# Two-layer cross-attention on one core: mask rows in one transfer on ScalarE's queue, normalisation and key projections placed elsewhere in the plan

## The edit

The mask rows of a layer come in one transfer, to four partitions at a stride of 32, in place of four transfers. For all but the first batch ScalarE issues it, behind the last group's exponentials of the unit ahead of the one that needs it; SyncE did so at places of its own order. The token "ln" comes ahead of a round where it followed one, and GpSimd takes its part of it ahead of the group's additions. In layer 1's last column tile "z" comes at the start of a group, and rounds follow the key projection by a "V" or "Q1". The order before the first unit, the first five units and two of the last ones are planned anew.

```diff
@@ -74,7 +74,7 @@
 
 
 OPEN = ["spread", "R", "max", "sum"]
-START = [V(j, 0) for j in range(J - 2)] + [K(0, 0), K(1, 0), "R", "R", K(2, 0), "R", V(10, 0), "R", V(11, 0), "R", "R", K(3, 0)]
+START = [V(j, 0) for j in range(6)] + [K(0, 0), K(1, 0), K(2, 0)] + [x for j in range(6, J) for x in (V(j, 0), "R")] + [K(3, 0)]
 
 
 def group(*tokens):
@@ -89,13 +89,14 @@
 def first_units():
 
     return [((0, 0, 0), plain(("spread", K(4, 0), "R"), g1=(K(5, 0), "R"), g5=("R", K(6, 0)))),
-            ((0, 1, 0), plain(g2=(K(7, 0), "R"), g4=(K(8, 0), "R"))),
-            ((0, 2, 0), plain(("spread", "max", K(9, 0), "sum", "R"), g1=(K(10, 0), "R"), g3=(K(11, 0), "R"))),
-            ((0, 3, 0), [["max", "sum"] + ["split"] * 2, group("split", "split", "q0", "spread"), group(K(0, 1), "R", "split", "split"),
-                         group(V(0, 1), "R", "split", "split"), group(K(1, 1), "R", "split", "split", V(1, 1), "R"),
-                         group("split", "split", V(2, 1), K(2, 1), "R", V(3, 1), "R")]),
+            ((0, 1, 0), plain(g1=("R", K(7, 0)), g3=("R", K(8, 0)))),
+            ((0, 2, 0), plain(("spread", "max", K(9, 0), "sum", "R"), g1=(K(10, 0), "R"), g3=("R", K(11, 0)), g4=("R", "split", "split"),
+                              g5=("R", "split", "split", "q0"))),
+            ((0, 3, 0), plain(("spread", "max", "sum", K(0, 1), "split"), g1=("R", "split", V(0, 1), "split"), g2=("R", "split", K(1, 1), V(1, 1)),
+                              g3=("R", "split", V(2, 1), "split"), g4=("R", "split", "split", K(2, 1)), g5=("R", V(3, 1), "R"))),
             ((0, 0, 1), [["max", "sum", V(4, 1)], group(V(5, 1), ("out", 0, 0)), group(V(6, 1), "ln", V(7, 1)),
-                         group("z", V(8, 1), "Q1", "spread", V(9, 1), "R"), group(V(10, 1), "R", V(11, 1), "R"), group("R", K(3, 1), "R", "R")])]
+                         group("z", V(8, 1), "Q1"), group("spread", V(9, 1), "R", V(10, 1), "R"),
+                         group("R", V(11, 1), "R", K(3, 1), "R", "R")])]
 
 
 def turn_of(b):
@@ -107,8 +108,8 @@
             ((0, 2, c), plain(g5=("R", K(11, c)))),
             ((1, 2, b), plain(g2=("R", "split"), g4=("R", "split"), g5=("R", ("out", 1, b - 1)) if b else ("R",))),
             ((0, 3, c), plain(g1=("R", "split"), g2=("R", "split", "q0"), g3=("R", "split"), g4=(V(0, d), "R", "split"), g5=("R", K(0, d)))),
-            ((1, 3, b), plain(OPEN + ["split"], g1=(V(1, d), "R", "split", "split", ("out", 0, c)), g2=(K(1, d), "R", "split", "ln"),
-                              g3=(V(2, d), "R", "split", "split", "z"), g4=(K(2, d), "R", "Q1"), g5=("R", V(3, d)))),
+            ((1, 3, b), plain(OPEN + ["split"], g1=(V(1, d), "R", "split", ("out", 0, c)), g2=(K(1, d), "ln", V(2, d), "R", "split", "split"),
+                              g3=("z", "R", "split", "split"), g4=(K(2, d), "Q1", "R"), g5=("R", V(3, d)))),
             ((0, 0, d), plain(OPEN + [V(4, d)], g1=(V(5, d), "R"), g2=(V(6, d), "R", V(7, d)), g3=(V(8, d), "R"),
                               g4=(V(9, d), "R", V(10, d)), g5=("R", V(11, d), K(3, d))))]
 
@@ -117,8 +118,8 @@
 
     c = b + 1
     rest = [((0, 3, c), plain(g5=("R", ("out", 1, b - 1)))),
-            ((1, 2, b), plain(g3=("R", ("out", 0, c)), g4=("R", "ln"))),
-            ((1, 3, b), [["max", "sum", "z"], group("Q1"), group("spread"), group("R", "R"), group("R", "R"), group("R", "R")]),
+            ((1, 2, b), plain(g2=("R", ("out", 0, c)), g3=("ln", "R"), g4=("z", "R"))),
+            ((1, 3, b), [["max", "Q1", "sum", "spread"], group("R"), group("R"), group("R"), group("R"), group("R", "R")]),
             ((1, 0, c), plain(g5=("R", ("out", 1, b)))), ((1, 1, c), plain()), ((1, 2, c), plain()),
             ((1, 3, c), [["max", "sum"]] + [group()] * (G - 1))]
     head = turn_of(b)[:4]
@@ -388,6 +389,12 @@
 
         SUMS, NUMER, RATIO = (slice(n * PW, (n + 1) * PW) for n in range(3))
 
+        def load_masks(eng, layer, b):
+
+            dst = max_keys[1 + layer:P:CG, :].bitcast(F32)
+            src = mask_dram[layer, b * J:(b + 1) * J, :].rearrange("j p -> (j p)").partition_broadcast(PAIRS)
+            eng.dma_start(dst, src).then_inc(s_maskw[layer], 16)
+
         block = stack.enter_context(nc.Block())
 
         @block.sync
@@ -422,12 +429,6 @@
 
                 sp.dma_start(bias_row[:, layer, :], bias_dram[layer, b * J:(b + 1) * J, :].rearrange("j p -> (j p)").partition_broadcast(PW)).then_inc(s_bias[layer], 16)
 
-            def load_masks(layer, b):
-
-                for q in range(PAIRS):
-                    dst = max_keys[q * CG + 1 + layer:q * CG + 2 + layer, :].bitcast(F32).rearrange("l (j p) -> l j p", j=J)
-                    sp.dma_start(dst, mask_dram[layer:layer + 1, b * J:(b + 1) * J, :]).then_inc(s_maskw[layer], 16)
-
             def load_vals1(ct, b):
 
                 sp.dma_start(a_part(ct), ctx[b].rearrange("(p j) d -> p j d", j=J)[:, :, ct * P:(ct + 1) * P]).then_inc(s_vals1[ct % 2], 16)
@@ -494,8 +495,8 @@
             sp.wait_ge(s_biasout, 64)
             load_bias(0, 0)
             sp.wait_ge(s_fill, FILLS)
-            load_masks(0, 0)
-            load_masks(1, 0)
+            for layer in range(2):
+                load_masks(sp, layer, 0)
 
             behind_job(("Q", KT - 1))
             load_wo(Wo0T)
@@ -529,8 +530,6 @@
             load_bias(0, 1)
             keep(1, 0)
             keep(1, 1)
-            behind_scores(AT[0, 3, 0])
-            load_masks(0, 1)
             keep(1, 2)
             behind_job(("out", 0, 0))
             load_wo(Wq1T)
@@ -579,8 +578,6 @@
                     sp.wait_ge(s_out, 16 * b)
                     load_x(c)
                 keep(d, 0)
-                behind_scores(AT[0, 3, c])
-                load_masks(0, d)
                 behind_maxima(AT[1, 3, b])
                 load_bias(1, c)
                 keep(d, 1)
@@ -593,7 +590,6 @@
                 behind_job(("Q1", c))
                 load_wo(Wo1T)
                 behind_scores(AT[1, 3, b])
-                load_masks(1, c)
                 load_mem_lo(0, c)
                 load_mem_hi(1, c)
                 behind_weights(AT[1, 3, b])
@@ -627,8 +623,6 @@
             load_x1(b)
             behind_job(("Q1", b + 1))
             load_wo(Wo1T)
-            behind_scores(AT[1, 3, b])
-            load_masks(1, b + 1)
             behind_weights(AT[1, 3, b])
             load_vals1(1, b + 1)
             behind_weights(AT[1, 0, b + 1])
@@ -740,7 +734,7 @@
                             pe.wait_ge(s_blk, 2 * u + 2)
                         if m == 3 and j == 0:
                             for one, batch in MASKS_IN.get(u, ()):
-                                pe.wait_ge(s_maskw[one], (batch + 1) * PAIRS * 16)
+                                pe.wait_ge(s_maskw[one], (batch + 1) * 16)
                             pe.wait_ge(s_free_dve, banks.freed(("turn", u)))
                         for h in range(RG):
                             mm = pe.matmul(sc_ps[(n + h) % SC][0:TP, jj * WH:(jj + 1) * WH], x[rows_of(h), :], y[rows_of(h), :],
@@ -934,6 +928,9 @@
                             else:
                                 act.wait_ge(s_job, banks.done(("sum", u - 1)))
                         nc.scalar.activation(tile_of(n).rearrange("p j c -> p (j c)"), sc_ps[n % SC][0:TP, 0:W], ACT.Exp).then_inc(s_exp, 1)
+                    if g == G - 1:
+                        for one, batch in MASKS_IN.get(u + 1, ()):
+                            load_masks(act, one, batch)
                     for x in AFTER[u][g]:
                         if x == "split":
                             split_hi(pieces // PIECES + 1, pieces % PIECES)
@@ -1182,23 +1179,23 @@
 
             for u in range(NU):
                 for g in range(G):
-                    if g == 0 and u and "spread" not in AFTER[u][0]:
+                    if g == 0 and u and AFTER[u][0][0] != "spread":
                         for h in range(RG):
                             add_up(u - 1, G - 1 - TAIL, h)
+                    if "ln" in AFTER[u][g]:
+                        b = banks.batch(u)
+                        for n in range(2):
+                            pool.wait_ge(s_var, 2 * b + n + 1)
+                            nc.gpsimd.tensor_tensor(rstd[:, n, :], vpe[:, n, :], minus_half[:, :], ALU.pow).then_inc(s_rstd, 1)
                     for x in AFTER[u][g]:
                         if x == "spread":
                             spread_queries(u + 1)
-                            if g == 0 and u:
+                            if g == 0 and u and AFTER[u][0][0] == "spread":
                                 for h in range(RG):
                                     add_up(u - 1, G - 1 - TAIL, h)
                         elif x == "weigh" and 1 <= g < G - 1 - TAIL:
                             for h in range(RG):
                                 add_up(u, g, h)
-                        elif x == "ln":
-                            b = banks.batch(u)
-                            for n in range(2):
```

(2 more changed lines are left out.)

## The program it belongs to

```python
def layer0(x, ctx, mask):                     # projected keys and values
    Q, K, V = heads(x @ Wq.T + bq), heads(ctx @ Wk.T + bk), heads(ctx @ Wv.T + bv)
    scores = where(mask, einsum('bhld,bhvd->bhlv', Q, K) / sqrt(16), -inf)
    o = einsum('bhlv,bhvd->bhld', softmax(scores), V)
    return layernorm(x + merge(o) @ Wo.T + bo) * ln_g + ln_b
def layer1(x, ctx, mask):                     # the context itself is keys and values
    z = layernorm(x) * gamma + beta
    Q, K, V = heads(z @ Wq1.T), heads(ctx), heads(ctx)
    ...                                       # the same attention
    return x + merge(o) @ Wout.T
out = layer1(layer0(x, ctx_4096, mask0), ctx_4096, mask1)
```

## The kernel as it stood

| | before |
|---|---|
| median of three runs | 1652.51 us (1651.44 to 1656.67) |
| profiled execution, its own time | 1652.7 us |
| its span | 1650.7 us |
| granted TensorE clock over the span | 0.961 |
| TensorE busy | 1538.4 us, 93% |
| VectorE busy | 890.5 us, 54% |
| ScalarE busy | 586.9 us, 36% |
| GpSimd busy | 677.5 us, 41% |
| chain that ended last | PE 82%, DVE 8%, DMA 3%, issue 3% |

### One profiled run, no edit

How to read it: one execution, slowest core, us unless ns; L and a number is a source line. 1 busy time by engine, 2 the same in 40 slices (tenths; PEclk the granted TensorE clock), 3 DMA queues, 4 the chain that set the end, 5 groups by cost and what they waited for, 6 DMA issues and landing times.

```text
span 1650.7 us, 42362 instructions
## 1 busy us (share of the span) xinstructions
PE 1538.4 (93%) x17920; PEld 1162.6 (70%) x17920; DVE 890.5 (54%) x2276; ACT 586.9 (36%) x1194; POOL 677.5 (41%) x662
## 2 busy tenths in 40 slices
PE   7898899998999899997999989999899998999797
PEld 4676677766777577875777667776677766776565
DVE  4254445764367534675356742567436764466363
ACT  3134224442344323442234423344234442344133
POOL 1143124652355323562245523455235632346254
PEclk9998999999999999998999989999999999999698
DMA  8754231445135451344413534144501554022210
GB/s 306 283 162 135 102 132 58 135 170 190 53 101 170 152 213 39 115 144 169 170 58 109 181 131 158 58 136 159 200 11 63 177 183 139 15 83 70 85 45 23
DMA packets 117288, 209.63 MB, mean 127 GB/s; under 512 B 9724, under 2 KB 90492, under 8 KB 116508
## 3 DMA queue, kind: packets, MB, share of 16 engines
q1 hardware_dynamic: 117100, 206.94, 37.0%
HBM read 153.96 MB, written 76.57 MB: 140 GB/s over the span
## 4 chain that ended last, share of the span: by engine, by line
PE 82%; DVE 8%; DMA 3%; issue 3%; SPq 1%; ACT 1%; POOL 1%; POOLq 0%; ACTq 0%; DVEq 0%
PE sc_ps L746 20%; PE job_ps L669 16%; PE job_ps L682 15%; PE pv_ps L767 11%; PE max_ps L706 9%; PE job_ps L782 4%; PE job_ps L793 4%; DVE max_ps L977 3%; PE job_ps L810 2%; DVE xt_lo L964 2%; DMA out_dram<-resid 1%; DMA max_keys<-mask_rows 1%; DVE norm L1079 1%; SPq L429 1%; ACT key_hi L876 1%
## 5 line engine op out<-in xcount | busy, mean ns | idle before, releaser
L977 DVE CUSTOM_DVE_ANT_0 max_ps<-max_ps,bias_row 112x500 f32<-112x500 f32 x768 | 506.5, 700 | 457.0 <-PE max_ps L706 456.9
L936 ACT ACTIVATE probs<-sc_ps 125x448 f32<-125x448 f32 x768 | 380.4, 542 | 515.4 <-PE sc_ps L746 490.9
L1181 POOL TENSOR_TENSOR acc<-acc,probs 125x448 f32<-125x448 f32 x384 | 440.3, 1172 | 162.6 <-ACT probs L936 162.6
L1181 POOL TENSOR_TENSOR acc<-probs 125x448 f32<-125x448 f32 x128 | 147.2, 1171 | 461.3 <-ACT probs L936 461.3
L746 PE MATMUL sc_ps<-max_rows,max_keys 64*125 64x224 f32 x1536 | 240.7, 278 | 14.1 <-DMA max_keys<-mask_rows 12.8
L767 PE MATMUL pv_ps<-probs,vals 125*32 125x112 f32 x6144 | 234.1, 271 | 0.5 <-ACT probs L936 0.5
L746 PEld LDWEIGHTS sc_ps<-max_rows,max_keys 64*125 64x125 f32 x1536 | 185.5, 194 | 19.8 <-DMA max_keys<-mask_rows 14.3
L767 PEld LDWEIGHTS pv_ps<-probs,vals 125*32 125x32 f32 x6144 | 138.3, 111 | 46.2 <-issue 3.5
L669 PE MATMUL job_ps<-xt_hi,wk_hi 128*128 128x500 f32 x384 | 161.8, 421 | 4.7 <-DVE xt_lo L964 4.7
L682 PE MATMUL job_ps<-wv_hi,xt_hi 128*125 128x512 f32 x384 | 161.6, 421 | 2.1 <-issue 1.1
L876 ACT ACTIVATE key_hi<-job_ps,cols 128x500 fp32r<-128x500 f32 x96 | 65.0, 678 | 258.8 <-PE job_ps L669 186.5
(11 more groups left out here) (92 smaller groups left out, 2430.9 us busy)
## 6 DMA issues: line engine op xcount, KB each, us to landing
vals<-in_ctx_dram SPq DMA_DIRECT2D x32, 750.0 KB
context_turned<-in_ctxT_dram SPq DMA_DIRECT2D x7, 3000.0 KB, 19.6
mem_hi<-context_hi SPq DMA_DIRECT2D x28, 750.0 KB, 6.4
xt_lo<-context_turned SPq DMA_DIRECT2D x21, 1000.0 KB, 5.3
context_hi<-xt_hi SPq DMA_DIRECT2D x21, 1000.0 KB, 4.5
context_lo<-xt_lo SPq DMA_DIRECT2D x21, 1000.0 KB, 7.2
mem_lo<-context_lo SPq DMA_DIRECT2D x27, 750.0 KB, 4.4
wo<-in_Wo0T_dram SPq DMA_DIRECT2D x8, 1024.0 KB, 7.0
```

Of the source, the lines that this page charges most:

```text
L936: nc.scalar.activation(tile_of(n).rearrange("p j c -> p (j c)"), sc_ps[n % SC][0:TP, 0:W], ACT.Exp).then_inc(s_exp, 1)
L977: nc.vector.tensor_tensor_reduce(out=bank, in0=bank, in1=bias_row[:, layer, c * CW:(c + 1) * CW], scale=1.0, scalar=FLOOR, op0=ALU.add, op ...
L1181: nc.gpsimd.tensor_tensor(acc[0:TP, h, :], first, probs[0:TP, n % RING * W:(n % RING + 1) * W], ALU.add).then_inc(s_acc, 1)
```

## Timing with the edit

The kernel now needs 2.3% less time.

The changed kernel takes 1616.36 us (median of four runs, 1614.49 to 1617.81) beside 1652.8 us for the kernel before, run beside it (four runs, 1651.44 to 1656.67): a ratio of 0.9769, 95% interval 0.9744 to 0.9794. The profiled execution took 1616.43 us with a span of 1614.6 us, 36.1 us under the span before. VectorE's busy time rose from 890.5 to 905.5 us.

A forecast was written before the change was run, and what follows sets the result against it. The prediction took TensorE, busy 93% of the span, to set the time; gains of 30 + 12 + 9 + 9 + 8 + 10 = 78 us, less a fifth, gave 62 us, so 1590 us, range 1570 to 1622.

The forecast's parts named there:

- The normalisation's 30 us: In six turns, normalisation placed directly behind the residual's addition ends before TensorE reaches the transposes; all 30 us of waiting go.
- a fifth of its 78 us: Held back from the summed gains, since a turn taken out of one place may wait at another; leaves 62 us.
- The clock behind the wait, 12 us: Behind the transposes' wait the clock was 0.58 for 6 us; counted as 2 us gained per turn, 12 us together.
- The mask rows, 9 us: TensorE's 12.8 us wait for mask rows shrinks to 4 us with ScalarE's queue free of context stores: 9 us gained.
- rows late behind the context stores: Strongest way to slower: 14 later mask transfers about 5 us late, ScalarE stands while issuing; 1668 us, chance of slower 0.04.
- Keys one group ahead, 9 us: Keys projected a group early, other work before the round that reads them: 9 of 12.3 us of waits gained.
- First and last units, 8 and 10 us: First: row maxima and split waits, 8 us. Last: wait before a turn and slow clock, less 4 us at transposes, 10 net.

## Afterwards

### Why the change gained 36 us, and not 62

The main cause of the gain lies in the six turns, the stretches between the layer 1 queries of one batch and the next, which went from 1157.3 to 1121.4 us: the normalisation fills a gap of 5 us in which VectorE stood idle, and the mask rows, in one transfer on ScalarE's queue, arrive in time. With the normalisation alone put back the kernel took 1636.95 us, and with the mask transfers alone put back 1632.57 us, beside 1616.36 us with the whole change. The forecast was 1590 us with a range of 1570 to 1622 us; the range held the time, the likeliest case was 26 us too low. That it was not further off is in part luck, for the terms missed both ways: the masks were worth more than was forecast, the normalisation, the clock and the first and last units less. Point by point:

- **The normalisation's 30 us.** The forecast took away all of the 30.2 us that the transposes had waited. That wait did go: the last step ended at 1139.6 us, and TensorE came at 1140.6 us. This is also the step that failed: the forecast counted the wait as gained in full, and looked at the transposes and not at the next thing on TensorE that needs VectorE. The change keeps a round and two splits in front of the key projection and puts the normalisation ahead of two more; the key projection then waits for the last split, 4.3 us a turn, 25.5 us in six turns where none was before. The forecast had held back a fifth of its 78 us, 16 us, for waits that come up elsewhere, and that was less.
- **Why the new wait is so long.** In one turn, between the residual's addition at 1131.7 us and the end of the last split at 1147.7 us, VectorE has hardly a gap. Some of its instructions take longer beside GpSimd's additions: the last step of the normalisation took 2.47 us in that turn, and two splits 3.11 us, where with those additions cut to 16 of 448 columns they took 0.54 and 1.29 us; the wait fell to 2.3 us a turn and the kernel took 1593.42 us. In one turn of the trace before the normalisation's last step took 2.42 us as well, but the two splits behind it only 1.25 us: GpSimd's additions of the next group now fall on the splits. The Trainium skill, "SBUF — State Buffer", section "Who interferes with whom", says that a VectorE instruction with two SBUF inputs contends with a GpSimd one that reads SBUF, and that `tensor_scalar` can too in some forms. The trace agrees: the slowed instructions are a `tensor_tensor` with two SBUF inputs (the splits) and a `tensor_scalar` (the normalisation's last step), while a row maximum, which reads a PSUM bank and one SBUF tile, took 0.71 us beside an addition and 0.72 us without.
- **The clock behind the wait, 12 us.** The forecast added what the lower clock behind the transposes had cost. The stretch at 0.58 there is gone, but one at 0.56 follows the new wait: the twelve matmuls of the key projection take 4.98 us there beside about 2.9 us elsewhere. In the turns TensorE's busy time still fell by 11.4 us, from 1099.3 to 1087.9 us, but little of it belongs to the normalisation: with it put back the busy time was 1089.8 us, 1.9 us more, and with the mask transfers put back 1093.7 us, 5.8 us more (one trace each).
- **The mask rows, 9 us.** This was too low: their wait fell from 12.8 to 1.2 us, and putting the old transfers back costs 16.2 us, 4.6 us more than the 11.6 us of the wait itself. The forecast counted a lower clock behind the normalisation's wait and none behind this one; with the old transfers TensorE's busy time in the turns is 5.8 us longer, and in one turn the clock behind the wait was 0.72 where it was 1.00 with the change. In one turn before, SyncE took 4.06 us to issue the four transfers, behind two context stores; ScalarE's one issue took 0.50 us. The forecast's worry, rows late behind the context stores, did not come true: in one turn they were asked for at 1115.5 us, and TensorE waited 0.5 us for them before it went on at 1121.6 us. The Trainium skill, "DMA: Bandwidth & Descriptors", section "Issuing engines are not separate DMA queues", says that issuing from several engines saves only the issuing engine's time, "usually small relative to the DMA itself". In this trace the issuing time was no small thing: of the 7.7 us from the first issue to the use of the rows four issues took 4.06 us, and with one issue of 0.50 us it was 6.2 us. No run here moves the same four transfers to another queue, so what the queue alone saves is not shown.
- **Keys one group ahead, 9 us.** The 12.3 us of waits for keys are gone. With the old places put back in the six turns the kernel took 1620.15 us, 3.8 us more; but the kernel before took 1645.85 us on that chip, and relative to it the difference would be about 9 us: the times don't settle this term. In the trace of that kernel 9.2 us of waits for keys were back, yet five of the six turns were within 0.4 us of those of the changed kernel. That speaks for the smaller value: where VectorE's chain sets the pace, a TensorE that comes earlier waits longer further on.
- **First and last units, 8 and 10 us.** With their old plan put back the kernel took 1620.54 us, 4.2 us more, or about 10 us relative to the kernel before on that chip. By stages of its trace the last units are worth 4.2 us and the first ones 1.5 us. The new last units lose the wait of 8.1 us in front of the turning of the row maxima and get 6.9 us in front of the transposes, where the forecast allowed 4 us; the normalisation's last step took 4.59 us there beside four additions of GpSimd, and the queries of layer 1 still ran at half clock (7.07 us beside 3.67 us in a turn). In the first units the splits still hold up the key projections, 5.6 us beside 4.7 us before, and the wait for the row maxima is 5.6 us beside 5.1 us. The stage up to the first queries of layer 1 took 222.3 us, and from 219.2 to 222.7 us in the other traces with this same plan, so that no gain over the 219.1 us of before can be seen there; what there is of one, 3.0 us, lies behind these queries.

The parts undone one at a time add up to 16.2 + 20.6 + 3.8 + 4.2 = 44.8 us, more than the 36.4 us of the whole; the last two are within the noise of their times. They are not independent: the transposes wait 7.8 us a turn for a normalisation put back into the new order of keys, and waited 5.0 us in the old one.

The last normalisation step of the kernel, in the trace after (VectorE, then GpSimd):

```profile
1500.37 4.59 DVE L1076 TENSOR_SCALAR norm<-resid,mv,rstd 56x512 f32<-56x512 f32 x1 [0.66 <-POOL rstd L1189]
```

```profile
1500.31 4.37 POOL L1178 TENSOR_TENSOR acc<-acc,probs 125x448 f32<-125x448 f32 x4
```

The first starts 0.06 us behind the additions and ends 0.28 us behind the last of them.

### What to carry to other kernels

When a wait on a late engine is taken away, follow that engine's queue to its next consumer before pricing the gain: here 30.2 us of one wait went and 25.5 us of another came, because the same VectorE chain feeds both. A value projection moved in front of the new wait gave 4.3 us or less, since it left a hole where it came from. With GpSimd's additions cut short, which leaves terms out of the sums, VectorE's chain became shorter and the kernel took 22.9 us less: the chain is where the rest of the gain lies. Undo the parts one at a time in the changed kernel, and don't expect them to add up.

### What was not expected of the hardware

A `tensor_scalar` of VectorE on SBUF, the last step of the normalisation, took 0.54 us with GpSimd at rest (the first one in the trace before), 2.47 us beside two additions of GpSimd in a row, and 4.59 us beside four: it ended only when the whole series had. The splits, a `tensor_tensor` on SBUF, and the additions both became longer: two of each, begun 0.4 us apart, took 3.11 and 2.99 us. Two splits with GpSimd at rest took 1.26 us, and two additions with VectorE at rest 2.26 us (in the trace before).
